# Splitting, transposing and copying the first two blocks in halves of eight heads

**Profile.** One profiled execution on the slowest core, in us unless ns is written; L12 is line 12 of the kernel. 1 busy time (PEld: TensorE's weight loads), 2 busy tenths in 40 slices (PEclk: granted clock), 3 DMA queues, 4 the chain that ended last, 5 costly groups with the idle time before them and its releaser, 6 DMA issues.

```text
span 249.9 us, 6652 instructions; the slowest of 8 cores (247.6 to 249.9 us)
## 1 busy us (share of the span) xinstructions
PE 226.7 (91%) x2548; PEld 166.4 (67%) x2548; DVE 147.5 (59%) x458; ACT 153.8 (62%) x421; POOL 87.4 (35%) x140
## 2 busy tenths in 40 slices
PE   6357788989869999999999999999999999999993
PEld 6324444756558888787567878775688787588851
DVE  2489658678785657775997675459765412800012
ACT  3433767766778867977768879887678542033310
POOL 6103648556855963494412121112211210000000
PEclk9997999999997999999999999999999999999999
DMA  6973659710653575137112300000110000110002
GB/s 148 221 220 70 173 124 354 192 56 31 178 162 87 146 206 118 45 84 216 39 45 79 84 13 0 3 0 3 42 45 4 1 3 0 42 45 3 0 0 84
DMA packets 12191, 21.01 MB, mean 84 GB/s; under 512 B 2240, under 2 KB 2240, under 8 KB 12160
## 3 DMA queue, kind: packets, MB, share of 16 engines
q1 hardware_dynamic: 12160, 20.59, 30.1%
HBM read 13.38 MB, written 2.10 MB: 62 GB/s over the span
## 4 chain that ended last, share of the span: by engine, by line
PE 80%; DVE 6%; ACT 6%; issue 3%; DMA 3%; POOL 1%; SPq 0%; DVEq 0%; ACTq 0%
PE f_bank L802 33%; PE f_bank L817 10%; PE t_bank L838 9%; PE o_bank L893 9%; PE s_bank L872 6%; PE t_bank L906 3%; PE m_bank L781 3%; DMA ctx_sb<-in_ctx 3%; PE m_bank L749 2%; ACT probs_t L494 2%; PE f_bank L846 2%; PE m_bank L770 2%; ACT queries L519 1%; ACT k_split L543 1%; PE s_bank L860 1%
## 5 line engine op out<-in xcount | busy, mean ns | idle before, releaser
L652 DVE CUSTOM_DVE_ANT_0 masked<-s_bank,mask 128x256 f32<-128x256 f32 (+1 forms) x128 | 60.4, 486 | 14.7 <-PE s_bank L872 12.5
L494 ACT ACTIVATE probs_t<-t_bank 128x256 f32<-128x256 f32 (+1 forms) x128 | 54.3, 434 | 3.6 <-PE t_bank L838 3.1
L471 ACT ACTIVATE hq<-f_bank,b_sb 128x256 fp8e4<-128x256 f32 x64 | 30.3, 473 | 39.6 <-PE f_bank L802 39.4
L437 POOL TENSOR_SCALAR_AFFINE_SELECT probs_t<-probs_t 128x512 f32<-128x512 f32 x48 | 30.1, 643 | 62.8 <-ACT probs_t L494 62.8
L838 PE MATMUL t_bank<-queries,keys 128*128 128x128 f16 x320 | 39.8, 223 | 8.0 <-ACT probs_t L494 8.0
L501 ACT ACTIVATE masked<-masked,nbias 128x256 f32<-128x256 f32 (+1 forms) x80 | 44.2, 553 | 1.4 <-DVE nbias L652 1.4
L872 PE MATMUL s_bank<-keys,queries 96*128 96x256 f16 (+1 forms) x128 | 39.4, 308 | 4.0 <-DVE nmax L652 2.3
L838 PEld LDWEIGHTS t_bank<-queries,keys 128*128 128x128 f16 x320 | 22.9, 98 | 24.0 <-ACT probs_t L494 13.4
L802 PE MATMUL f_bank<-xt_hi,w_hi 128*128 128x256 f16 x256 | 38.4, 272 | 0.1
L802 PE MATMUL f_bank<-xt_lo,w_hi 128*128 128x256 f16 x256 | 38.4, 272 | 0.0
L802 PE MATMUL f_bank<-xt_hi,w_lo 128*128 128x256 f16 x256 | 38.4, 272 | 0.0
(11 more groups left out here) (83 smaller groups left out, 295.7 us busy)
## 6 DMA issues: line engine op xcount, KB each, us to landing
y<-in_L_ffn_w SPq DMA_DIRECT2D x20, 256.0 KB, 3.3
hq<-in_L_ffn_w SPq DMA_DIRECT2D x12, 256.0 KB, 4.3
ctx_sb<-in_ctx SPq DMA_DIRECT2D x8, 256.0 KB, 6.8
x<-in_x SPq DMA_DIRECT2D x8, 256.0 KB, 6.7
out_y<-y SPq DMA_DIRECT2D x8, 256.0 KB, 2.0
queries<-packed_q SPq DMA_DIRECT2D x14, 128.0 KB, 2.4
keys<-packed_k SPq DMA_DIRECT2D x12, 128.0 KB, 3.0
queries<-packed_q SPq DMA_DIRECT2D x14, 64.0 KB, 2.8
```

The costliest lines, as they stand in the source:

```text
L437: nc.gpsimd.affine_select(out=corner, in_=corner, compare_op=ALU.is_ge, fill=0.0, base=0, pattern=[[0, GRP], [-1 if before else 1, P]], ch ...
L471: nc.scalar.activation(hq[:, f, s % 2, :], f_bank[(f + 1) % 2][:, 0:HALF * P], ACT.Relu, bias=b1_sb[:, f:f + 1], saturate=False).then_inc( ...
L494: nc.scalar.activation(probs_t[:, u % PROBS, h % GRP, 0:width * P], tile[:, 0:width * P], ACT.Exp, scale=SCALE).then_inc(expt_done, 1)
L652: nc.vector.tensor_tensor_reduce(masked[:, m % 3, 0:width * P], tile[:, 0:width * P], mask[:, col:col + width * P], scale, BIG, ALU.add, A ...
```

**Starting point.**

| what | value |
|---|---|
| median of three runs | 250.97 us |
| time of the profiled execution | 251.63 us |
| its span on the slowest core (core 5) | 249.9 us |
| spans of cores 0, 3, 7 | 247.6, 248.0, 248.0 us |
| PE busy, share of the span | 226.7 us, 91% |
| DVE, ACT, POOL busy | 147.5, 153.8, 87.4 us |
| chain of waits, shares of PE / DVE / ACT / DMA | 80 / 6 / 6 / 3% |
| PE busy in 0 to 16 us, core 5 | 8.64 us |
| PE busy in 40 to 60, 80 to 100 us, core 5 | 18.06, 20.00 us |
| granted TensorE clock in 16 to 20, 20 to 24 us, core 5 | 0.73, 0.84 |
| the same, core 0 | 0.50, 0.78 |

**Task.**

```python
x = x + tanh(g_xattn[0]) * xattn(layernorm(x), ctx, ctx)     # 16 heads of 32; keys and values are ctx
x = x + tanh(g_ffn[0]) * ffn(layernorm(x), w1, b1, w2, b2)

def xattn(q, k, v):                       # after splitting into heads
    w = einsum('bhnd,bhmd->bhnm', q, k) / sqrt(32)
    w = w * mask + NEG * (1.0 - mask)     # mask: |n - m| <= 128
    return einsum('bhnm,bhmd->bhnd', softmax(w), v)

def ffn(x, w1, b1, w2, b2):               # w1: 2048 x 512, w2: 512 x 2048
    hq = float_quantize(relu(x @ w1.T + b1), 4, 3)
    return float_quantize(hq @ float_quantize(w2, 4, 3).T + float_quantize(b2, 5, 10), 5, 10)
```

**Patch.** The preparation of blocks 0 and 1 leaves the slot loop and stands ahead of it, as a list of instructions on each engine. Block 0's queries and both key blocks are split (low parts), transposed and copied for heads 0 to 7 first, and for heads 8 to 15 after. The six half transposes go to six different half-filled banks, ordered q0, k0, q0, k0, k1, k1. The third rows of the first halves are copied by VectorE, those of the second halves by ScalarE (three copies of 32 x 1024). Slot 0 waits for first halves only; the second halves are awaited in slot 8. Block 0 of x is loaded ahead of block 0 of ctx. Block 1's statistics move from slot -5 to slot 0 and its transposes from slot 3 to slot 7; its low part is now made by GpSimd; block 2's queries come eight slots later. The 7 + 3 warm-up matmuls become 24 ahead of everything on TensorE, and slots 0 to 3 get their extra matmul behind the scores.

```diff
-STATS1_AT, NORM1_AT, Q_HI_AT, Q_LO_AT = QT_AT - 8, QT_AT - 5, QT_AT - 4, QT_AT - 2
+STATS1_AT, NORM1_AT, Q_HI_AT, Q_LO_AT = QT_AT - 7, QT_AT - 5, QT_AT - 4, QT_AT - 2
+Q_LATER = {1: 11, 2: 8}
-WARM_UP = {K_HI_AT: 7, QT_AT + 1: 3}
-FILLED = range(40)
+WARM_UP = 24
+FILLED = range(4, 40)
-    return [n for n in range(blocks) if t == at + HEADS * n + (7 if n == 1 else 0)]
+    return [n for n in range(Q_DIRECT, blocks) if t == at + HEADS * n + Q_LATER.get(n, 0)]
-    CLOCK = range(K_HI_AT, FFN_AT + FFN_SLOTS * HALVES + 4)
+    CLOCK = range(0, FFN_AT + FFN_SLOTS * HALVES + 4)
...
+        def early_bank(kind, n, pairs):
+            banks = {("qT", 0): (m_bank, f_bank[1]), ("kT", 0): (o_bank, t_bank[0]), ("kT", 1): (f_bank[0], t_bank[1])}
+            return banks[kind, n][0 if pairs == FIRST else 1]
...
         def _(sp):
+            sp.dma_start(x1_of(0), x_rows[0]).then_inc(x_landed[0], 16)
             sp.dma_start(ctx_of(0), ctx_rows[0]).then_inc(ctx_landed[0], 16)
-            sp.dma_start(x1_of(0), x_rows[0]).then_inc(x_landed[0], 16)
...
+            # GpSimd, ahead of the loop
+            pool.wait_ge(veps1_done, 1)
+            nc.gpsimd.tensor_tensor(rstd1[:, 0:1], veps1[:, 0:1], mhalf[:], ALU.pow).then_inc(rstd1_done, 1)
+            k_lo(0)
+            k_lo(1)
...
+            # ScalarE, ahead of the loop
+            k_hi(0)
+            act.wait_ge(norm1_done, 1)
+            for pairs, done in ((FIRST, q_hi_first), (SECOND, q_hi_done)):
+                hs = heads_of(pairs)
+                nc.scalar.activation(q_split[:, 0, hs, 0, :], by_head(norm1[:])[:, hs], ACT.Copy).then_inc(done, 1)
+            k_hi(1)
+            q_odd_copy(FIRST, qT_first, q_odd_first)
+            k_odd_copy(0, FIRST, kT_first, k_odd_first)
+            k_odd_copy(1, FIRST, kT_first, k_odd_first)
+            q_odd_copy(SECOND, qT_done, q_odd)
+            k_odd_copy(0, SECOND, kT_done, k_odd)
+            k_odd_copy(1, SECOND, kT_done, k_odd)
+            k_hi(2)
+            act.wait_ge(q_even, 1)
+            act.wait_ge(q_odd, 1)
+            nc.scalar.activation(both(queries[2 * DH:3 * DH, 0], SECOND), both(queries[0:DH, 0], SECOND),
+                                 ACT.Copy).then_inc(q_rows[0], 16)
+            for n in range(K_DIRECT):
+                act.wait_ge(k_even, n + 1)
+                act.wait_ge(k_odd, n + 1)
+                nc.scalar.activation(both(keys[2 * DH:3 * DH, n], SECOND), both(keys[DH:2 * DH, n], SECOND),
+                                     ACT.Copy).then_inc(k_rows[n], 16)
...
+            # VectorE, ahead of the loop: statistics, norm and low part of block 0, then
+            q_even_copy(FIRST, qT_first, q_even_first)
+            k_even_copy(0, FIRST, kT_first, k_even_first)
+            q_third_rows(FIRST, q_even_first, q_odd_first, q_rows_first, 1)
+            k_third_rows(0, FIRST, k_even_first, k_odd_first, k_rows_first, 1)
+            k_even_copy(1, FIRST, kT_first, k_even_first)
+            k_third_rows(1, FIRST, k_even_first, k_odd_first, k_rows_first, 1)
+            q_even_copy(SECOND, qT_done, q_even)
...
+                # VectorE, in slots 0 and 1, behind the slot's scores
+                if t in range(K_DIRECT):
+                    k_even_copy(t, SECOND, kT_done, k_even)
...
+            # TensorE, ahead of the loop
+            for _ in range(WARM_UP):
+                nc.tensor.matmul(f_bank[1][:, 0:P], ident[:], ident[:], start=True, stop=True)
+            for n, pairs, q_lo, q_done, k_lo, k_done in ((0, FIRST, q_lo_first, qT_first, k_lo_first, kT_first),
+                                                         (0, SECOND, q_lo_done, qT_done, k_lo_done, kT_done),
+                                                         (1, FIRST, None, None, k_lo_first, kT_first),
+                                                         (1, SECOND, None, None, k_lo_done, kT_done)):
+                if n < Q_DIRECT:
+                    pe.wait_ge(q_lo, n + 1)
+                    transpose_pairs(early_bank("qT", n, pairs), q_split[:, n], pairs).then_inc(q_done, 1)
+                pe.wait_ge(k_lo, n + 1)
+                transpose_pairs(early_bank("kT", n, pairs), k_split[:, n], pairs).then_inc(k_done, 1)
...
-                    if h == 0:
+                    if m == 0:
+                        pe.wait_ge(q_rows_first, 1)
+                        pe.wait_ge(k_rows_first, K_DIRECT)
+                    if h == (HEADS // 2 if n == 0 else 0):
                         pe.wait_ge(q_rows[n % QUERIES], q_rows_of(n))
```

More of the change, by code:

```diff
@@ L89, in key_due @@
 def key_due(t, at, blocks):
-    return [n for n in range(blocks) if t == at + (2 if n == 1 else HEADS * n)]
+    return [n for n in range(K_DIRECT, blocks) if t == at + HEADS * n]
 def query_due(t, at, blocks):
-    return [n for n in range(blocks) if t == at + HEADS * n + (7 if n == 1 else 0)]
+    return [n for n in range(Q_DIRECT, blocks) if t == at + HEADS * n + Q_LATER.get(n, 0)]
 def head(t, lag, blocks):
@@ L232, in flamingo_block @@
         kT_done, k_even, k_odd = sem("kT_done"), sem("k_even"), sem("k_odd")
+        k_lo_first, kT_first, k_rows_first = sem("k_lo_first"), sem("kT_first"), sem("k_rows_first")
+        q_hi_first, q_lo_first, qT_first = sem("q_hi_first"), sem("q_lo_first"), sem("qT_first")
+        q_rows_first = sem("q_rows_first")
+        k_even_first, k_odd_first = sem("k_even_first"), sem("k_odd_first")
+        q_even_first, q_odd_first = sem("q_even_first"), sem("q_odd_first")
         q_packed, k_packed = sem("q_packed"), sem("k_packed")
@@ L325, in flamingo_block, with split_rows, heads_of, even_rows @@
         jobs.sort()
-        def split_bank(kind, n):
-            return {("kT", 0): o_bank, ("kT", 1): f_bank[0], ("qT", 0): m_bank}.get((kind, n), m_bank)[:].bitcast(F16)
+        def split_rows(bank):
+            return bank[:].bitcast(F16).rearrange("p (h t) -> p h t", h=PAIRS)
+        FIRST, SECOND = slice(0, PAIRS // 2), slice(PAIRS // 2, PAIRS)
+        def heads_of(pairs):
+            return slice(2 * pairs.start, 2 * pairs.stop)
+        def early_bank(kind, n, pairs):
+            banks = {("qT", 0): (m_bank, f_bank[1]), ("kT", 0): (o_bank, t_bank[0]), ("kT", 1): (f_bank[0], t_bank[1])}
+            return banks[kind, n][0 if pairs == FIRST else 1]
+        def even_rows(kind, n, pairs):
+            return split_rows(early_bank(kind, n, pairs))[0:2 * DH, pairs]
+        def odd_rows(kind, n, pairs):
+            return split_rows(early_bank(kind, n, pairs))[2 * DH:4 * DH, pairs]
+        def both(block, pairs):
+            return block.rearrange("p (o e) t -> p o e t", o=2)[:, :, pairs, :]
         block = stack.enter_context(nc.Block())
@@ L380, in _ @@
                 for f in range(FT):
-                    if t == W1_AT + W1_STEP * (f - W1_STAGES) + 2:
+                    if t == max(0, W1_AT + W1_STEP * (f - W1_STAGES) + 2):
                         if f >= W1_STAGES:
@@ L416, in _, with k_lo @@
             nc.gpsimd.memset(nmax[:], 0.0).then_inc(nmax_ready, 1)
+            def k_lo(n):
+                pool.wait_ge(k_hi_done, n + 1)
+                for pairs, done in ((FIRST, k_lo_first), (SECOND, k_lo_done)):
+                    hs = heads_of(pairs)
+                    nc.gpsimd.tensor_tensor(k_split[:, n, hs, 0, :], by_head(ctx_of(n))[:, hs], k_split[:, n, hs, 1, :],
+                                            ALU.subtract).then_inc(done, 1)
+            pool.wait_ge(veps1_done, 1)
+            nc.gpsimd.tensor_tensor(rstd1[:, 0:1], veps1[:, 0:1], mhalf[:], ALU.pow).then_inc(rstd1_done, 1)
+            k_lo(0)
+            k_lo(1)
             for t in CLOCK:
@@ L441, in _ @@
                 for n in query_due(t, Q_LO_AT, BLOCKS):
[L442 to L445, removed]
+                    pool.wait_ge(q_hi_done, n + 1)
+                    nc.gpsimd.tensor_tensor(q_split[:, n % 2, :, 1, :], by_head(norm1[:]),
+                                            q_split[:, n % 2, :, 0, :], ALU.subtract).then_inc(q_lo_done, 1)
                 for k in range(W2_PIECES):
@@ L462, in _, with k_hi, q_odd_copy, k_odd_copy @@
         def _(act):
+            def k_hi(n):
+                act.wait_ge(ctx_landed[n], 16)
+                if n >= 2:
+                    act.wait_ge(kT_done, n - 1)
+                nc.scalar.activation(k_split[:, n % 2, :, 1, :], by_head(ctx_of(n)), ACT.Copy).then_inc(k_hi_done, 1)
+            def q_odd_copy(pairs, ready, done):
+                act.wait_ge(ready, 1)
+                nc.scalar.activation(queries[0:2 * DH, 0, PAIRS:HEADS, :][:, pairs], odd_rows("qT", 0, pairs),
+                                     ACT.Copy).then_inc(done, 1)
+            def k_odd_copy(n, pairs, ready, done):
+                act.wait_ge(ready, n + 1)
+                nc.scalar.activation(keys[0:2 * DH, n, PAIRS:HEADS, :][:, pairs], odd_rows("kT", n, pairs),
+                                     ACT.Copy).then_inc(done, 1)
+            k_hi(0)
+            act.wait_ge(norm1_done, 1)
```

(86 more changed lines are left out.)

**Estimate beforehand.** TensorE's wait at the start was taken as the bound. The first mask some 5.4 us earlier, less about 1 us, left a gain of 4.5 us: predicted 246.5 us, range 244.7 to 248.9.

**Outcome.** Change in run time: +0.7%.

The changed kernel is slower. Its runs stand at 1.007 times the kernel before (95% interval 1.005 to 1.0091), about 1.8 us of 250.5, small but clear of the noise; the medians of 20 runs each are 253.24 and 250.45 us. The forecast was 246.5 us.

What follows compares the result with a forecast made beforehand.

Steps and rivals of the forecast that it cites:

- the 1 us that it takes off for all the rest: Deduction of about 1 us for ScalarE's added path, a late first w1 tile and TensorE's clock, leaving 4.5 us.
- A delay at the start is carried to the end nearly whole: Start to end: two cores' spans, 249.9 and 247.6 us, differ by as much as their first masks.
- The first mask near 12.1 us, 5.4 us earlier: Start, slot 0: after block 1's ctx lands at 8.66 us, halved preparation gives first scores near 11.7, mask near 12.1.
- Eight slots again cost about 5.5 us: First eight slots: block 1's statistics and norm enter, block 2's leave; cost stays that from 17.47 to 22.95 us.
- Block 2's statistics leave these slots, so the move is a relief: Slots 0 to 4: block 2's statistics and norm leave, offsetting block 1's; eight slots again cost about 5.5 us.
- ScalarE's added path ends just before slot 8, near 16.6 us: ScalarE: three half copies, block 2's high part and three 1 us third-row copies end before slot 8, about 17.6 us.
- the strongest way to lose: ScalarE falls behind, slot 8 and exponentials wait, block 1's later queries arrive late, half clock lasts: 252 us; slower 0.07.

**Why the prediction was wrong.**

The cause of the loss, first. The change issues the four DMAs of block 2's queries behind the eight bulk loads of 256 KB. On core 2 the last of them lands 8.85 us after its issue, VectorE stands still before it may pack block 3's queries in slot 29 (2.5 us on core 2, 0.3 to 3.0 us on six of the eight cores), and slots 28 to 32 take 7.6 us on core 2 instead of 5.7. The forecast has no term for this: from slot 8 on it has nothing but the 1 us that it takes off for all the rest. With the bulk loads moved from slot 16 to slot 27, behind these DMAs, and nothing else edited, the ratio to the kernel before fell from 1.007 to 0.998; and moving block 2's queries alone in the old kernel raised it to 1.008. With the bulk loads issued right behind the queries' DMAs, these landed in about 2.2 us on core 2 instead of 7 to 8, so it is the order that delays them. A second cause of the same size ate the gain that should have outweighed the first: the 24 warm-up matmuls end at 9.5 to 10.9 us, in front of the transposes. With 14 of them the ratio was 0.997. With both edits it was 0.993.

Point by point:

- **A delay at the start is carried to the end nearly whole: right in one pair, half right in the other.** With 14 warm-up matmuls in place of 24 the first mask came 2.6 us earlier and the time fell by 1.0%, about 2.6 us. With the bulk loads in slot 27 in both kernels, the same edit brought the first mask 2.2 us earlier and the time fell by 0.5%, 1.3 us.
- **The first mask near 12.1 us, 5.4 us earlier: wrong, on both sides.** The forecast put the transposes right behind block 1's low part, by the durations, and never set the 24 warm-up matmuls into TensorE's order. They took 7.1 to 8.6 us, and the first mask came at 14.0 us in the median. The half copies themselves were sized about right: a half copy on ScalarE takes 0.59 us (0.5 forecast), half the third rows on VectorE 0.42 (0.35), and with 14 matmuls the mask did start at 11.4 us. On the other side, 17.47 us was the first mask of the latest of eight cores; the median before was 15.6. The real lead was 1.6 us in the median and 3.2 on the latest core.
- **Eight slots again cost about 5.5 us: wrong.** 22.95 us is the mask of slot 7, not of slot 8, which starts at 24.11: the old cost was 6.6 us on that core and 6.5 in the median. After the change it was 8.0. VectorE carries two more half copies and block 1's statistics and norm there. The rest goes with the clock. Core 3, whose granted clock stayed at 1.00 from 12 to 24 us, needed 7.1 us; core 1, which ran at 0.50 (1.2 GHz) from 16 to 20 us, needed 8.06. The same holds in the changed kernel and in the four variants of it that kept block 2's queries late: the 11 cores that stayed at 1.00 took 7.1 us each, the 29 others 7.4 to 8.1. So of the 1.5 us more, about 0.6 stands at full clock, and about 0.9 goes with the half clock. Before, the half clock counted for little: 6.56 us on core 0 (0.50 in the same stretch), 6.39 on core 7 (1.00). The windows of core 1 and core 3 after (busy of PE, PEld, DVE, ACT, POOL; then granted clock, DMA share, GB/s):

```profile
16.00:20.00 4.00, 3.40 (x10) 1.01 (x11) 3.65 (x15) 2.71 (x4) 2.83 (x3) 0.50 0.76 231
```

```profile
16.00:20.00 4.00, 2.44 (x19) 1.18 (x18) 3.22 (x13) 2.65 (x5) 2.33 (x4) 1.00 0.28 102
```

  TensorE does fewer instructions at the low clock (10 against 19 matmuls in four microseconds) and is busy longer with them.
- **Block 2's statistics leave these slots, so the move is a relief: the direction was right, and it is half of the account.** With block 2's queries put back the eight slots took 9.9 us, 1.9 more; 1.2 us of that, on core 0, is a wait for a buffer from which GpSimd still makes block 1's low part, so the work alone isn't priced. What the forecast left out is the other half: where the moved DMAs end up in the queue of SP (SyncE), which issues all of them. The issue rows of the queue were there to be read, with the bulk loads at 30 us and the queries' DMAs ahead of them.
- **ScalarE's added path ends just before slot 8, near 16.6 us: right that it ends before, with room.** Its last third-row copy ended at 17.6 us on core 0, 4.4 us ahead of slot 8. It was also named as the strongest way to lose, and it was not the way; of that story only the half clock counted. The keys of block 2 played a small part that the forecast hadn't named: they are issued behind block 1's now later queries, and TensorE waits for them at slot 16 by 0.2 to 1.6 us on six cores.
- **1 us taken off for the rest: too little.** From slot 0 to slot 32 the kernel took 36.5 us in the median, before 32.9: 3.6 us more. Of these 1.5 lie in slots 0 to 8, 1.0 in 8 to 16, 0.5 in 16 to 28 and 1.3 in 28 to 32, where it was 1.9 on core 2 (medians of each stretch over all eight cores, so that they don't add up exactly).

What stays open: with 14 warm-up matmuls and the bulk loads in slot 27 the kernel is 0.7% faster than the one before, not the 1.8% of the forecast. Slots 0 to 8 still take 7.7 us, slots 8 to 16 7.8 instead of 6.9. No run took the half clock or the keys' wait away by itself. Core 3 of the changed kernel, which kept the full clock and had no wait in slot 29, had a span of 245.5 us, against 248.0 before.

**What to carry to other kernels.**

When a step is moved to a later slot, follow its DMAs into the issuing queue and look at what is now issued just ahead of them: a small transfer that somebody will soon wait for should not stand behind a bulk load, and moving the bulk only part of the way gives the wait to the next small transfer (here from the queries to the keys, at 3% of the time). Fillers that keep an engine busy stand in that engine's order like everything else; set them in the sum with their measured duration, up to the moment when the first real operand is ready. And a run that undoes one part can bring back a wait that the part had removed, so a second run that leaves the part in place and takes away its suspected cost is what separates the two.

**What the runs showed of the hardware.**

A stall of TensorE of about 5 us cost more than itself. With the bulk loads in slot 22, TensorE of core 0 waited 4.8 us for keys; the granted clock then was 0.50 for the five microseconds from 50 us and 0.84 in the next five, and slots 32 to 40 took 13.3 us instead of 10.6. On core 4, which had 0.66 and then 1.00 in these windows after a wait as long, they took 12.2.

The warm-up matmuls ran at two speeds while the granted clock is shown as 1.00 for the whole stretch. The stretch from 6 to 8 us of the changed kernel, the matmuls of the warm-up alone, on core 0 and then on core 3 (busy time of PE and of PEld, which is TensorE's weight loads, granted clock, DMA share, GB/s):

```profile
6.00:8.00 2.00, 2.00 (x11) 2.00 (x11) 1.00 1.02 260
```

```profile
6.00:8.00 2.00, 2.00 (x21) 2.00 (x20) 1.00 1.04 289
```

Core 3 makes 21 passes where core 0 makes 11, and the median weight load of a pass was 333 ns against 192. The same 24 matmuls took 8.31 and 7.10 us. Here the recorded clock doesn't show the difference; the durations do. No run shows why the cores differ.
